# Transformer block on one core: fetches of the last expert's step and down products of the shared expert issued at other points

## The edit

In the last expert, the fetch of values and inverses for batch t is issued, for t from 1 to 6, after the reload of queries and keys and of soft_rep, ahead of the loads of scalar_rep and of the small stacked inputs; for t = 0 it stays where it was. In the shared expert, each down product is issued one hidden block later than before: block 1 of tile t - 1 after the first gate block of tile t, block 2 after the second, block 0 of tile t after the third gate block and the transposition of the dense weights. The addition of out_ps to y moves on VectorE from behind the first gate product to behind the second.

```diff
                     gate(t, s, 0)
-                    if not first:
-                        add(t - 1, 1 - s, loaded(t, s))
                     softmax_b(t)
                     gate(t, s, 1)
                     if not first:
+                        add(t - 1, 1 - s, loaded(t, s))
                         experts_b(t - 1)
...
                 def tile(t, s, first):
                     gates(t, s, 0, first)
                     if not first:
+                        down(t - 1, 1)
+                    gates(t, s, 1, first)
+                    if not first:
                         down(t - 1, 2)
-                    gates(t, s, 1, first)
-                    down(t, 0, first)
                     gates(t, s, 2, first)
                     turn_dense(t, first)
-                    down(t, 1)
+                    down(t, 0, first)
                     if not first:
                         turn_soft(t - 1, t + 1)
...
                     pick_entries(t)
                 tiles(pe, tile)
+                down(B - 1, 1)
                 down(B - 1, 2)
                 turn_soft(B - 1, B)
...
                     if refill:
                         fetch_pair(1)
+                    if last and 1 <= t <= IN_LOOP:
+                        fetch_batch(t)
                     if more:
                         load_srep(*following)
                         load_cats(n + 1, e, t + 1)
...
                     if not last:
                         load_weights(e + 1, t)
-                    elif t <= IN_LOOP:
-                        if t == 0:
-
-                            sp.wait_ge(out_done, 2 * 8 * e)
-                            sp.wait_ge(piece_split, NP * F)
-                            sp.dma_start(wo_raw, a["shared"][:, SG + SD:SALL]).then_inc(wo_in, 16)
-                        reached(sp, yn_ready, KC * t)
-                        sp.wait_ge(r_kept, 16 * (t + 1))
-                        fetch_y(sp, g, yp, y_in, t)
-                        fetch_inverses(sp, g, rden, y_in, t)
+                    elif t == 0:
+
+                        sp.wait_ge(out_done, 2 * 8 * e)
+                        sp.wait_ge(piece_split, NP * F)
+                        sp.dma_start(wo_raw, a["shared"][:, SG + SD:SALL]).then_inc(wo_in, 16)
+                        fetch_batch(0)
...
+                def fetch_batch(b):
+                    reached(sp, yn_ready, KC * b)
+                    sp.wait_ge(r_kept, 16 * (b + 1))
+                    fetch_y(sp, g, yp, y_in, b)
+                    fetch_inverses(sp, g, rden, y_in, b)
```

## The computation

```python
def _moe_forward(...):
    scores = softmax(x @ gate_weight.T)
    topk_w, topk_idx = top_k(scores, 6)
    w_dense = zeros((T, 64)).at[arange(T)[:, None], topk_idx].add(topk_w)
    flat = w_dense[:, inv_mapping]
    scalar = flat.sum(-1)
    soft = softmax(where(flat == 0, -1e9, flat))
    outs = vmap(expert)(...)                       # 8 experts, weighted by scalar
    y = einsum('fth,tf->th', outs, scalar)
    sh = silu(h @ sh_gate_W.T) * (h @ sh_up_W.T) @ sh_down_W.T
    return y + sh
xn = _layernorm(x)
return x + attention(xn) + ffn(xn)                 # attention ends in y @ Wo + bo
```

## Baseline

| what | value |
| --- | --- |
| time, median of 3 runs | 1399.06 us (1398.57 to 1401.02) |
| time of the profiled execution | 1401.3 us, span 1399.6 us |
| granted TensorE clock, mean | 0.978 |
| TensorE busy | 1303.2 us (93%) |
| VectorE busy | 953.8 us (68%) |
| GpSimd busy | 742.2 us (53%) |
| ScalarE busy | 698.5 us (50%) |
| chain that ended last | PE 61%, DVE 4%, DMA 4%, issue 4%, ACT 3%, SPq 2%, POOL 2% |

### Profiler output for the unedited kernel

How to read it: one execution, slowest core, us unless ns; L and a number is a source line. 1 busy time by engine, 2 the same in 40 slices (tenths; PEclk the granted TensorE clock), 3 DMA queues, 4 the chain that set the end, 5 groups by cost and what they waited for, 6 DMA issues and landing times.

```text
span 1399.6 us, 25366 instructions
## 1 busy us (share of the span) xinstructions
PE 1303.2 (93%) x6528; PEld 884.1 (63%) x6528; DVE 953.8 (68%) x2301; ACT 698.5 (50%) x1187; POOL 742.2 (53%) x787
## 2 busy tenths in 40 slices
PE   6996999589999999999999999999999999988996
PEld 5785777256666666666666666666666666656664
DVE  6884777556766677677667766776776667756544
ACT  4554455245555445555555555554554545545442
POOL 1433222236665655555566656565666655576663
PEclk9998999789999999999999999999999999999998
DMA  5876122223233332332233333233322333233442
GB/s 183 260 244 193 40 70 78 76 69 96 81 101 102 97 87 92 105 97 87 80 106 101 95 99 99 84 90 99 102 92 88 98 98 100 86 123 104 137 136 99
DMA packets 109482, 149.59 MB, mean 107 GB/s; under 512 B 18912, under 2 KB 56928, under 8 KB 108192
## 3 DMA queue, kind: packets, MB, share of 16 engines
q1 hardware_dynamic: 109344, 148.00, 35.0%
HBM read 109.40 MB, written 38.14 MB: 105 GB/s over the span
## 4 chain that ended last, share of the span: by engine, by line
PE 61%; DVE 4%; DMA 4%; issue 4%; ACT 3%; SPq 2%; POOL 2%; DVEq 0%; ACTq 0%; POOLq 0%
PE expert_gu L1478 8%; PE expert_gu L84 5%; PE y_ps L1554 5%; PE expert_gu L85 5%; PE expert_gu L86 5%; PE score_ps L1535 4%; PE low_ps L84 4%; PE low_ps L86 4%; PE low_ps L85 4%; PE expert_out L84 3%; PE max_ps L1520 3%; PE expert_out L86 3%; PE expert_out L85 3%; DMA piece_raw<-r_scr 3%; PE y_ps L1520 1%
## 5 line engine op out<-in xcount | busy, mean ns | idle before, releaser
L1434 POOL TENSOR_TENSOR h<-h,scalar_rep 128x512 f32<-128x512 f32 (+1 forms) x128 | 165.3, 1291 | 361.8 <-DVE h L1193 305.2
L1301 ACT ACTIVATE prob<-score_ps 128x512 f32<-128x512 f32 x256 | 152.8, 597 | 328.8 <-PE score_ps L1535 327.0
L1125 DVE CUSTOM_DVE_ANT_0 max_ps<-max_ps,causal_bf 128x384 f32<-128x384 f32 (+3 forms) x357 | 169.6, 475 | 114.6 <-PE max_ps L1520 100.6
L84 PE MATMUL expert_gu<-x_hi,expert_w 128*128 128x512 f32 x384 | 186.9, 487 | 2.8 <-issue 2.8
L1377 POOL TENSOR_TENSOR eh_lo<-h,eh_hi 128x512 fp32r<-128x512 f32 (+1 forms) x128 | 161.4, 1281 | 17.0 <-ACT eh_hi L1250 14.0
L86 PE MATMUL expert_gu<-x_hi,expert_w 128*128 128x512 f32 x384 | 151.6, 395 | 0.0
L85 PE MATMUL expert_gu<-x_lo,expert_w 128*128 128x512 f32 x384 | 151.4, 394 | 0.0
L1535 PE MATMUL score_ps<-q_stack,k_stack 99*128 99x512 bf16 (+3 forms) x512 | 124.5, 304 | 8.4 <-DMA q_stack<-row_max_t 3.6
L84 PE MATMUL expert_out<-eh_hi,expert_w 128*128 128x512 f32 x256 | 113.2, 442 | 15.7 <-DVE eh_lo L1084 15.3
L1520 PE MATMUL max_ps<-k_stack,q_stack 96*128 96x384 bf16 (+3 forms) x357 | 108.7, 305 | 14.1 <-DVE row_max L1125 12.6
L1520 PEld LDWEIGHTS max_ps<-k_stack,q_stack 96*128 96x128 bf16 x357 | 34.7, 97 | 121.3 <-DVE row_max L1125 62.0
(11 more groups left out here) (209 smaller groups left out, 3211.5 us busy)
## 6 DMA issues: line engine op xcount, KB each, us to landing
soft_rep<-sw_scr SPq DMA_DIRECT2D x128, 128.0 KB
scalar_rep<-sw_scr SPq DMA_DIRECT2D x64, 256.0 KB, 3.5
qk_scr<-qk_split SPq DMA_DIRECT2D x64, 192.0 KB, 3.1
v_scr<-v_tok SPq DMA_DIRECT2D x8, 1024.0 KB, 4.0
v_stack<-v_scr SPq DMA_DIRECT2D x32, 256.0 KB, 3.2
y_scr<-low SPq DMA_DIRECT2D x32, 256.0 KB, 2.1
q_stack<-qk_scr SPq DMA_DIRECT2D x64, 96.0 KB
k_stack<-qk_scr SPq DMA_DIRECT2D x64, 96.0 KB
```

The lines of the kernel that those rows point to most:

```text
L84: nc.tensor.matmul(out, w_hi, x_hi, start=start, stop=False)
L1125: nc.vector.tensor_tensor_reduce(out=bank[:, 0:wd], in0=bank[:, 0:wd], in1=g["causal_bf"][:, TT - wd:TT], scale=1.0, scalar=NEG, op0=ALU.a ...
L1301: nc.scalar.activation(o, s_ps[:], ACT.Exp, scale=SCALE).then_inc(exped, 1)
L1434: nc.gpsimd.tensor_tensor(h[c][rows], h[c][rows], srep[rows], ALU.mult).then_inc(scaled, 1)
```

## A guess before measuring

The prediction took TensorE to set the pace, stopping for short chains of other engines; 8 us from the shared expert and 8 us from the last gave 1399 - 8 - 8 = 1383 us. Predicted 1382.5 us, range 1377 to 1391.

## On the chip

The edit saved 1.7% of the run time.

The change takes the kernel from 1399.7 us to 1376.04 us (medians of four runs each, 1375.37 to 1376.23 after); the ratio is 0.9826, 95% interval 0.9808 to 0.9844. The profiled execution after it has a span of 1373.6 us against 1399.6 us.

The account below looks back on a forecast made before the run.

Parts of the forecast that it names:

- one or two for the clock: Whole kernel: a steadier clock after fewer stops could add one or two us of gain, left out of the sum.
- both terms of 8 us: Shared expert: 8 us from idle time before down products; last expert: 8 us from waits hanging on moved fetches.
- Shared expert, 8 us predicted: Shared expert: TensorE's 11.2 us of idle time goes unless VectorE takes over; counted as 8 us.
- the 11.2 us of idle time: Shared expert, before the down products: TensorE waits for GpSimd's h_lo; one gate block later all 11.2 us go.
- VectorE's round through a tile: Shared expert: VectorE's loop bounds a tile at about 15.0 us, against 16.2 us before.
- That moving the addition costs nothing: Shared expert, VectorE: the addition only changes its place ahead of soft; no cost was counted.
- Last expert, 8 us predicted: Last expert: TensorE's waits for eh_lo hang on ScalarE's rounding, which waits for the fetch; 8 us counted.
- the first wait (5.1 us, step 1): Last expert, step 1: TensorE's 5.1 us wait hangs on the fetch of batch 0, which isn't moved, and stays.
- the four later waits, 8.8 us: Last expert, after step 1: four waits of TensorE for eh_lo, 8.8 us in all, hang on moved fetches.
- The way to end slower: Early fetch delays SyncE's loads in six steps, VectorE's later addition holds up shared tiles; about 1411 us, slower given 0.03.
- Held back by the reload of keys in steps 1 and 3: Last expert: the reload of keys ahead of the fetch holds it back in steps 1 and 3; even steps gain several microseconds.

## Afterwards

### Why the prediction came out low

The forecast was 1382.5 us (1377 to 1391) and faster; 1376.04 us was measured. The direction and both places were right. The sum was too small, 16 us (and perhaps one or two for the clock) against 23.7 us, and the measured time lies 1 us below the range. By the traces both terms of 8 us were too small; the times of the two parts by themselves, about 11 us each, have intervals that reach down to 7 us.

**Main cause of the measured outcome.** TensorE sets the pace, and the change takes most of its stops away in two places. In the shared expert a down product no longer stands right behind the chain of ScalarE, VectorE and GpSimd that makes its input: a tile fell from 16.2 to 14.66 us, and with this part alone the kernel took 1388.64 us (ratio 0.9920). In the last expert (steps 0 to 7) the fetched attention values come earlier, and ScalarE, in whose queue TensorE's next input stands behind them, no longer waits for them: with the fetches alone moved it took 1388.81 us (ratio 0.9924). The two gains, 11.2 and 10.6 us by these ratios (9.0 and 8.9 us by the medians of that series), add up to the 24 us of the whole within the intervals.

**Shared expert, 8 us predicted, about 11 us measured.** Two steps failed.

First, the 11.2 us of idle time shown in front of the down products were taken as the price of the waits. (The product that waited was not that of the block whose gate products had just ended, as the prediction has it, but of the block before.) In the timeline of TensorE before the change (start, length, instruction, idle before) the wait at 196.85 shows 0.51 us, but consecutive products start 0.23 us apart and this one starts 0.91 us after the last, and the next one after 0.35 us.

```profile
195.71 0.40 PE L85 MATMUL gu<-x_lo,sh_hi 128*128 x1
195.94 0.40 PE L86 MATMUL gu<-x_hi,sh_lo 128*128 x1
196.85 0.50 PE L84 MATMUL out_ps<-h_hi,sh_hi 128*128 128x512 f32 x1 [0.51 <-POOL h_lo L677]
197.20 0.40 PE L85 MATMUL out_ps<-h_lo,sh_hi 128*128 128x512 f32 x1
```

That is (0.91 - 0.23) + (0.35 - 0.23) = 0.8 us for 0.51 us recorded. Two such waits a tile make 1.6 us, and the tile fell by 1.56 us. Six full tiles make 9.4 us, the first two and the end bring it to 13.2 us for the stage. About 2 us of that were given back at the start of the experts: from the last transposition of soft to step 1 of the first expert it took 53.2 us instead of 51.2 us, with a lower granted clock (0.63 and 0.91 against 0.66 and 1.00). All three traces with the whole shared-expert part moved have 53.2 to 53.4 us there, the four with the down products of block 0 and 2 in their old places 50.2 to 51.2 us; why the clock is lower wasn't tried.

Second, the gain was cut from 11.2 to 8 us because VectorE's round through a tile was put at 15.0 us. (Uncut, the 11.2 us would have met the measured gain by luck, since the higher price and the 2 us given back nearly cancel.) The round isn't a constant. The length of one of its instructions came from what ran beside it. First the kernel before, then the kernel after (timeline):

```profile
200.93 1.27 POOL L677 TENSOR_TENSOR h_lo<-silu,h_hi 128x512 fp32r<-128x512 f32 x1 [4.13 <-ACT h_hi L628]
200.94 1.54 DVE L562 TENSOR_TENSOR soft<-route_work,per_expert 128x256 f32<-128x256 f32 x1
```

```profile
191.98 1.28 POOL L676 TENSOR_TENSOR h_lo<-silu,h_hi 128x512 fp32r<-128x512 f32 x1 [2.70 <-ACT h_hi L627]
...
193.11 0.43 DVE L562 TENSOR_TENSOR soft<-route_work,per_expert 128x256 f32<-128x256 f32 x1
...
194.47 0.60 PE L707 MATMUL route_turn<-ident,soft 128*72 128x128 f32 x4
```

Begun 0.01 us behind a GpSimd instruction it took 1.54 us and ended 0.28 us after that one; in the new order it starts 0.15 us before that one ends and takes 0.43 us. So VectorE's round got 1.1 us shorter with the move, and no bound was met: soft is ready 0.9 us before TensorE turns it at 194.47. Had the multiplication still taken 1.54 us, soft would by these numbers have been about 0.2 us late in a tile of 14.66 us, an estimate. By the Trainium skill, "SBUF — State Buffer", section "Who interferes with whom", a VectorE instruction with two inputs in SBUF and a GpSimd instruction that reads SBUF share an interface, and the second to issue is blocked until the first has ended; the trace agrees with 1.54 against 0.43 us.

**That moving the addition costs nothing** was right, and it mattered more than the prediction said: with the down products moved and the addition left in its old place the kernel took 1418.74 us, 20.7 us more than before the change, because VectorE then waits up to 4.5 us a tile for the last down product before it can do the softmax that TensorE needs.

**Last expert, 8 us predicted, about 11 us measured with the fetches moved alone, 15.0 us between the traces before and after.** The step that failed is the price again: 8.8 us of recorded waits were taken as all that the moved fetches could give, the clock was put at one or two us for the whole kernel and kept out of the sum, and the transfers behind the fetches in SyncE's queue were left out. That the first wait (5.1 us, step 1) stays because its fetch isn't moved was right: it is 5.8 us after. That the four later waits, 8.8 us, go with the moved fetches was right (the third of them was 0.2 us), but for the last of them only half of the reason. In the traces the expert lost 15.0 us, nearly all of it in three pieces:
- The waits for eh_lo, TensorE's input from the low-rank part, went in steps 3 and 5. The stretch from a step's first low-rank product to the last product of the next low-rank projection shrank by 6.1 us in step 3 (10.99 to 4.92), for 3.76 us in the record, and by 2.2 us in step 5 (7.11 to 4.92), for 1.9 us. The excess in step 3 goes with the clock: granted 0.87 in that stretch before and 1.00 after, with products 0.43 us apart behind the stop. The Trainium skill, "TensorE: Matmul & The Clock Gate", section "What's actually happening", has the same two levels and the fall after idling; the spacings of 0.43 and 0.23 us in this trace agree with a clock nearly halved. When one fetch was put back by itself, its wait came out at only 1.5 us, the clock didn't fall and the kernel took 1377.06 us, so the price of a long wait is read from one trace here and wasn't shown by a run. It also differs between executions: with the fetches in their old places and only the shared expert changed, the same wait was 1.26 us and the stretch from step 3 to step 4 23.0 us instead of 26.2 us, while other steps took longer and the whole expert 179.9 us, as before.
- The rows of maxima for step 6 leave SyncE earlier, 9.9 us behind the first low-rank product of step 5 instead of 14.3 us, since no fetch stands in the queue right ahead of them any more. TensorE had waited 1.5 us for them, most of the other 1.8 us of that step. For step 4 the same wait grew from 0.5 to 1.0 us.
- The last step and the end lost 4.7 us. The 3.0 us wait of step 7 hung on two things at once: on ScalarE, held up by the normalized values, and on VectorE, which waited 3.7 us for the sums of the last batch, whose fetch stands behind the last moved one. Before the change ScalarE came free at 1369.16 and VectorE's product was there at 1369.20, and only then could the rounding for TensorE start (timeline, start and length first):

```profile
1368.49 0.71 DVE L1080 TENSOR_TENSOR low_ps<-low_ps,soft_rep 64x512 f32<-64x512 f32 x1
...
1368.58 0.58 ACT L1301 ACTIVATE prob<-score_ps 128x512 f32<-128x512 f32 x1
1369.23 0.59 ACT L1278 ACTIVATE eh_hi<-low_ps 64x512 fp32r<-64x512 f32 x1
```

The sums were issued at 1359.46, 5.4 us ahead of step 7's low-rank products; after the change at 1335.44, 8.1 us ahead, and VectorE's wait for them is gone. Moving the values alone would have left TensorE waiting for the sums (with the rounding of the values taken out of its way it still waited 4.9 us for them), so the prediction had the wait right and named half of what it hung on. The granted clock from step 7 to the end rose as well, from 0.85 to 0.94.

The rounding on ScalarE taken as the whole path would have been wrong: with ScalarE's order changed and the fetches left late, the eh_lo waits of steps 1, 3 and 5 went and the kernel still took 1398.32 us (ratio 0.9984, interval up to 1.0002), because the late fetches then held up the row maxima (7.8 us in two waits) and the sums (5.7 us) in SyncE's queue. The gain comes from the earlier place in that queue, for the moved fetches and for what stands behind them.

**The way to end slower**, that the early fetch holds SyncE at its wait and delays scalar_rep and the stacked inputs, didn't come about: no wait of TensorE after the change names them.

**Held back by the reload of keys in steps 1 and 3**: true in step 1, where the fetch comes out 14.2 us behind the first low-rank product instead of 15.2 us; in step 3 it is 7.2 instead of 14.2 us, in steps 2 and 5, which have no reload, 3.0 and 1.9 us instead of 9.0 and 11.2 us. It cost little, as steps 2 and 4 had no eh_lo wait to lose.

### What to carry to other kernels

Price a short stop of TensorE from start to start, less the usual spacing, and look at the clock behind the longer ones: the idle time in the record is a lower bound (0.5 us recorded cost 0.8 us, and in one execution 3.8 us recorded went with 6.1 us). A bound worked out for a second engine holds only as long as the same instructions overlap; check which of them were stretched by a neighbour before you cut a gain by it. When two engines wait for late transfers ahead of the same instruction, both have to be moved. When a transfer moves in an in-order queue, follow everything that stands behind it as well, and when a product moves, move its reader on the other engine with it.

### What the runs showed of the hardware that was not expected

- A multiplication of 128x256 on VectorE took 1.54 us when it started 0.01 us behind a GpSimd subtraction of 1.27 us, and 0.43 us when it started 0.15 us before one ended. The other way round, GpSimd's subtraction took 1.49 instead of 1.28 us when it started 0.10 us behind such a multiplication.
- With the down products moved and the addition left in its old place, stops of 2.3 and mostly 0.9 us in a tile, with TensorE busy in between, went with a lower granted clock in some tiles and not in others: 18.15 us at 1.00, 19.75 us at 0.91 and 22.0 us at 0.81 for the same instructions.
